# A deformable convolution and a Mamba-style block on one core: the first attention convolution by column halves, and the output's store in four parts

**Profile.** One profiled execution on the slowest core, in us unless ns is written; L12 is line 12 of the kernel. 1 busy time (PEld: TensorE's weight loads), 2 busy tenths in 40 slices (PEclk: granted clock), 3 DMA queues, 4 the chain that ended last, 5 costly groups with the idle time before them and its releaser, 6 DMA issues.

```text
span 16291.1 us, 179969 instructions
## 1 busy us (share of the span) xinstructions
PE 12767.1 (78%) x47232; PEld 7840.2 (48%) x47232; DVE 11114.6 (68%) x12535; ACT 9636.9 (59%) x20979; POOL 5728.3 (35%) x4760
## 2 busy tenths in 40 slices
PE   5777878788787878878778787877878778787835
PEld 4454554545445454554545445454453545545412
DVE  3585875848668485784848758486684857848585
ACT  1375674747657375674756647476574756747433
POOL 6451441514325052350614415143250523516100
PEclk7878778787887978779787787878879687797857
DMA  5442332423334242342423324233341423424100
GB/s 162 117 131 70 115 110 76 130 78 106 89 95 127 61 124 72 113 121 62 133 71 112 107 78 129 77 106 90 97 128 60 127 71 112 119 67 130 54 1 13
DMA packets 662468, 1563.83 MB, mean 96 GB/s; under 512 B 76952, under 2 KB 347484, under 8 KB 650556
## 3 DMA queue, kind: packets, MB, share of 16 engines
q0 software_dynamic: 368640, 1208.25, 25.9%
q1 hardware_dynamic: 289980, 302.80, 6.2%
q10 hardware_dynamic: 2304, 33.56, 0.5%
HBM read 1338.15 MB, written 206.14 MB: 95 GB/s over the span
## 4 chain that ended last, share of the span: by engine, by line
PE 42%; DVE 23%; DVEq 14%; issue 9%; ACT 6%; DMA 2%; POOL 2%; ACTq 1%; SPq 0%; POOLq 0%
PE psum L1253 6%; PE psum L1132 6%; DVEq L897 6%; PE psum L1066 5%; DVE arena L901 4%; PE psum L1262 4%; PE psum L1076 3%; DVEq L889 3%; PE psum L1085 2%; DVE arena L906 2%; DVE arena L868 2%; DVE arena L872 2%; DVE arena L870 2%; DVE arena L923 2%; DVEq L877 2%
## 5 line engine op out<-in xcount | busy, mean ns | idle before, releaser
L636 POOL DMA_INDIRECT gathered<-cell_table,index x2880 | 3243.1, 1126 | 2971.3 <-PE psum L1066 1957.0
L636 POOL DMA_INDIRECT arena<-cell_table,index x1440 | 1992.7, 1384 | 2083.7 <-PE psum L1066 1787.5
L1076 PE MATMUL psum<-samples_t,pack 128*128 128x128 f32 x9216 | 1861.6, 386 | 273.3 <-ACT samples_t L423 273.3
L423 ACT COPY samples_t<-psum 128x384 f32<-128x384 f32 x1536 | 716.7, 467 | 2228.6 <-PE psum L1066 1980.6
L1165 PE MATMUL psum<-arena,pack 32*128 32x512 f32 x1024 | 844.9, 917 | 1463.3 <-DVEq L920 1463.3
L1076 PEld LDWEIGHTS psum<-samples_t,pack 128*128 128x128 f32 x9216 | 1738.0, 291 | 463.2 <-ACT samples_t L423 463.2
L1066 PE MATMUL psum<-pack,gathered 128*128 128x128 f32 x11520 | 1572.5, 296 | 442.2 <-DVE gathered L810 288.2
L1066 PEld LDWEIGHTS psum<-pack,arena 128*128 128x128 f32 x6912 | 1324.8, 216 | 1057.7 <-issue 1056.9
L1066 PE MATMUL psum<-pack,arena 128*128 128x128 f32 x6912 | 1536.9, 408 | 360.6 <-DVE arena L992 241.7
L436 ACT ACTIVATE arena<-arena,weight 128x128 f32<-128x128 f32 x5760 | 1734.5, 390 | 6.9 <-DMA arena<-cell_table,index 6.7
L436 ACT ACTIVATE gathered<-gathered,weight 128x128 f32<-128x128 f32 x5760 | 1730.2, 389 | 1.7 <-DMA gathered<-cell_table,index 1.4
(11 more groups left out here) (164 smaller groups left out, 21064.7 us busy)
## 6 DMA issues: line engine op xcount, KB each, us to landing
cell_table<-arena SPq DMA_DIRECT2D x64, 2112.5 KB
gathered<-cell_table,index POOLq DMA_INDIRECT x2880, 3.8
arena<-in_x SPq DMA_DIRECT2D x16, 2048.0 KB, 7.6
image<-in_x SPq DMA_DIRECT2D x16, 2048.0 KB, 7.8
x_dram<-image SPq DMA_DIRECT2D x16, 2048.0 KB, 10.2
arena<-x_dram SPq DMA_DIRECT2D x16, 2048.0 KB, 7.8
out<-arena ACTq DMA_DIRECT2D x16, 2048.0 KB, 7.2
arena<-cell_table,index POOLq DMA_INDIRECT x1440
```

Source lines behind the costliest of these rows:

```text
L636: pool.indirect_dma_start(gathered[m][:, n * CORNERS * C:(n + 1) * CORNERS * C], None, table, bass.IndirectOffsetOnAxis(ap=index[:, at:at ...
L1076: last = pe.matmul(psum[:, V_BANK, 0:TILE], wt("wconv")[:, n * C:(n + 1) * C], samples_t[:, n, :], start=n == 0, stop=n == TAPS - 1)
```

**Timings so far.**

| what | value |
|---|---|
| median of three runs | 16272.06 us |
| the profiled execution's own time | 16293.11 us |
| its span, first to last instruction | 16291.1 us |
| mean granted TensorE clock | 0.793 of full speed |
| busy, share of the span | PE 78%, DVE 68%, ACT 59%, PEld 48%, POOL 35% |
| line 1253, the first attention convolution | 2304 passes, 1013.6 us busy |
| line 1262, the second | 1536 passes, 661.8 us busy |
| PE's idle time ahead of line 1020 put down to the store | 184.2 us |

**Computes.**

```python
def cab(x, p):                       # channel attention, on the layer-normed image
    t = gelu(conv2d(x, p['cab_w1'], p['cab_b1'], 1), approximate=False)   # 128 -> 42 channels, 3 x 3
    t = conv2d(t, p['cab_w2'], p['cab_b2'], 1)                            # 42 -> 128 channels, 3 x 3
    s = t.mean((2, 3), keepdims=True)
    s = relu(conv2d(s, p['ca_w1'], p['ca_b1'], 0))
    s = sigmoid(conv2d(s, p['ca_w2'], p['ca_b2'], 0))
    return t * s
...
x = inp * p['skip_scale'] + ss2d(layernorm(inp, ...), p)
c = cab(layernorm(x, ...), p)
x = x * p['skip_scale2'] + c          # the output
```

**Patch.** The first convolution is done for two pieces at a time. A tap's stationary operand now holds the 42 channels once. The matmul of an even piece writes to partitions 0 to 41 and that of the odd one to partitions 64 to 105, in alternation, so that they use the lower and the upper half of the array's columns. The number of matmuls and their moving data (512 columns each) are as before. The four banks 0, 1, 4 and 5 take turns (`hidden_bank`). ACT still does two Gelu instructions for a piece, both now from the one copy of the result. TensorE waits for layer-norm pieces and for free banks once a pair, and signals `hidden_done` by 2 at the end of a pair.

The last addition on DVE is done in four instructions of 1024 elements, each followed by a DMA of that quarter, 512 KB, from ACT; the counts of `stored` change with it. TensorE's wait at the head of the loop is taken out; those of ACT and POOL stay.

```diff
+STORES = 4
...
-        cab1 = carve(SCR + L + PAIRS * C, 128, TAPS * CM2)
+        cab1 = carve(SCR + L + PAIRS * C, 128, TAPS * CM)
...
+        def hidden_bank(q):
+            return q // 2 % 2 * 4 + q % 2
...
# ACT
                 for q in range(CH):
                     act.wait_ge(S["hidden_done"], b * CH + q + 1)
-                    act.activation(inner_rows(hidden_v[0:CM, :, :], q), wide(psum[0:CM, q % 2, :]), ACT.Gelu, bias=cab1b[0:CM, 0:1])
-                    act.activation(hidden_v[HALF:CM2, 1 + 8 * q:9 + 8 * q, 0:W], wide(psum[HALF:CM2, q % 2, :]), ACT.Gelu,
-                                   bias=cab1b[HALF:CM2, 0:1]).then_inc(S["hidden_ready"], 1)
+                    half = slice(q % 2 * HALF, q % 2 * HALF + CM)
+                    src = wide(psum[half, hidden_bank(q), :])
+                    act.activation(inner_rows(hidden_v[0:CM, :, :], q), src, ACT.Gelu, bias=cab1b[half, 0:1])
+                    act.activation(hidden_v[HALF:CM2, 1 + 8 * q:9 + 8 * q, 0:W], src, ACT.Gelu,
+                                   bias=cab1b[half, 0:1]).then_inc(S["hidden_ready"], 1)
...
-                act.wait_ge(S["x1_added"], b + 1)
-                own_wait(act)
-                act.dma_start(one_image(out, b), x1).then_inc(S["stored"], 16)
+                for i in range(STORES):
+                    at = slice(i * L // STORES, (i + 1) * L // STORES)
+                    act.wait_ge(S["x1_added"], b * STORES + i + 1)
+                    own_wait(act)
+                    act.dma_start(one_image(out, b)[:, at], x1[:, at]).then_inc(S["stored"], 16)
...
-                    act.wait_ge(S["stored"], 16 * (b + 1))
+                    act.wait_ge(S["stored"], 16 * (b * STORES + 1))
...
# DVE
-                v.scalar_tensor_tensor(x1, branch, pool_sum[:, CH + 1:CH + 2], x1, ALU.mult, ALU.add).then_inc(S["x1_added"], 1)
+                for i in range(STORES):
+                    at = slice(i * L // STORES, (i + 1) * L // STORES)
+                    v.scalar_tensor_tensor(x1[:, at], branch[:, at], pool_sum[:, CH + 1:CH + 2], x1[:, at],
+                                           ALU.mult, ALU.add).then_inc(S["x1_added"], 1)
...
# PE
-                for q in range(CH):
-                    pe.wait_ge(S["ln_ready"], (2 * b + 1) * CH + min(q + 2, CH))
-                    if q >= 2:
-                        pe.wait_ge(S["hidden_ready"], b * CH + q - 1)
+                for p in range(CH // 2):
+                    pe.wait_ge(S["ln_ready"], (2 * b + 1) * CH + min(2 * p + 3, CH))
+                    if p >= 2:
+                        pe.wait_ge(S["hidden_ready"], b * CH + 2 * p - 2)
                     for n in range(TAPS):
-                        last = pe.matmul(psum[0:CM2, q % 2, :], cab1[:, n * CM2:(n + 1) * CM2], tap_rows(padded_v, q, n),
-                                         start=n == 0, stop=n == TAPS - 1)
-                    last.then_inc(S["hidden_done"], 1)
+                        for i in range(2):
+                            q = 2 * p + i
+                            last = pe.matmul(psum[i * HALF:i * HALF + CM, hidden_bank(q), :], cab1[:, n * CM:(n + 1) * CM],
+                                             tap_rows(padded_v, q, n), start=n == 0, stop=n == TAPS - 1)
+                    last.then_inc(S["hidden_done"], 2)
...
                 with pe.Fori(0, B - 1) as b:
-                    pe.wait_ge(S["stored"], 16 * (b + 1))
                     layer1(b, True)
```

More of the change, by code:

```diff
@@ L369, in _ @@
             sp.wait_ge(S["table_ready"], B * 64)
-            sp.wait_ge(S["stored"], 16 * (B + 1))
+            sp.wait_ge(S["stored"], 16 * (B * STORES + 1))
         @block.scalar
@@ L656, in layer1 @@
                 own_wait(pool)
-                pool.wait_ge(S["stored"], 16 * (b + 1))
+                pool.wait_ge(S["stored"], 16 * (b * STORES + 1))
                 own_wait(pool)
@@ L1330, in layout @@
         dtw[:, k, :, k] = a["L1_conv_dt_w"][k].reshape(2, C, R).transpose(0, 2, 1)
-    cab1 = np.zeros((C, TAPS, CM2), np.float32)
-    cab1[..., :CM] = a["L1_conv_cab_w1"].reshape(CM, C, TAPS).transpose(1, 2, 0)
-    cab1[..., HALF:] = cab1[..., :CM]
+    cab1 = a["L1_conv_cab_w1"].reshape(CM, C, TAPS).transpose(1, 2, 0)
     w2 = a["L1_conv_cab_w2"].transpose(1, 2, 3, 0)
```

**Predicted.** PE was taken to bound the first convolution, with the output's store also on the chain of waits. 488 - 5 + 25 + 3 = 511 us off the 16272 us median gave 15761 us, range 15695 to 16020.

**Outcome.** New time over old: 0.9676, so faster.

The changed kernel takes 15742.92 us (median of four runs, 15731.2 to 15757.44) against 16271.64 us for the kernel before beside it; the ratio is 0.9676, with a 95% interval of 0.9659 to 0.9693. The forecast was 15761 us. The profiled execution took 15757.44 us, its span is 15755.4 us: 535.7 us shorter than before.

The account below looks back on a forecast made before the run.

Parts of the forecast that it names:

- full overlap: First convolution: passes on the two column halves run side by side, 31.5 us an image, 488 us off; chance 0.70.
- the clock's share: First convolution: time lost to the lower clock at its head, 22 us in all, left unchanged.
- lag: First convolution: the second half runs one slot behind the first, making 73 slots an image from 72 pairs.
- Passing between whole array and halves: Around the first convolution: the pipeline could run empty twice an image, charged at 5 us in all.
- The hidden weight loads: First convolution: the next pass's weight load, 0.171 us for 106 columns, lies wholly within the running pass.
- the slower rival: First convolution: each of 2304 passes pays openly for its weight load, 263 us, total 16512 us; chance 0.10.
- Half overlap: First convolution: only the middle two of four passes coincide, 46.5 us an image, total 16001 us; chance 0.10.
- The store: Image end: quarter stores and no PE wait gain 25 us over 14 images, plus 3 us at the very end.
- The landing: Output store: all four quarters land 8.6 us after the last addition's start, at 1.53 us each plus 1.1 fixed.
- The three more additions: DVE's last addition split in four: the extra instructions cost between 0.2 and 0.65 us, taken as 0.25.

Follow-up runs that it names:

- The strips' version: The changed kernel with three taps of each piece in the second convolution done for two pieces side by side on separate row strips: 15657.27 us, ratio 0.9619.

**Why the prediction was right, point by point.**

- *The convolution, full overlap, 31.5 us and the clock's share.* Right, and shown by the return to 63.65 us on one half. Expected 488 us off, measured 489.3. Two small errors cancelled: both halves begin at once, so there are 72 slots and no lag; and every image now begins at the lower clock (0.94 or 0.95 in all windows, where three images were at 1.00 before), so that it costs 27 us and not 22. That they cancelled is luck.
- *Passing between whole array and halves, 5 us.* Small, as forecast, and smaller than charged: line 1276 is busy for 663.5 us where line 1262 was for 661.8, 0.1 us an image. The strips' version pays 0.41 us for two passages.
- *The hidden weight loads*, on which the slower rival hung. They are hidden: 118 ns each, two for every 429 ns. By the Trainium skill, "TensorE: Matmul & The Clock Gate", Part 3: Packing small matmuls, a load overlaps running matmuls only where the row group differs, so they should not have been. Measurement decides against that sentence here, for halves as for the whole array; the same section also speaks of loads into a background weight buffer, which no run here tells apart.
- *Half overlap.* It rested on a strict order of issue. The order isn't strict: passes of one half begin up to four passes early, and all 144 of an image go in 72 slots of two.
- *The store, 25 and 3 us.* Right in size at the head and the end: 14 x 1.55 = 22 us, and 11.4 - 8.5 = 2.9 us at the end. My reasons were half right: ACT's wait is the one that counts, as I had written, but PE's removed wait is worth nothing by itself. The landing was mis-sized: ACT could go on 10.1 us after the addition's start, not 8.6. In the last image the quarters did take 2.7 to 3.0 us, near the 2.6 that the sum had for one; why they take 3.4 to 4.7 inside the loop no run shows. The slack between the table load and the end of line 750 was thus 0.3 us, where the sum had 11.3 - 9.9 = 1.4: that the gain held was a near thing. The three more additions cost 4.87 - 4.48 = 0.39 us and not 0.25.
- *What was left out.* 511 us expected, 528.7 us between the medians. The clock in the offset-pixel stage gave 18.9 us of it on 13 images, by the profiled executions; no part of the change was meant to do that, and the sum had put it at nothing. The terms that the sum had came out at 489 us for the convolution, where 488 were forecast, and 25 for the store, where 28 were; the 18 us beyond the forecast are about what that stage gave.

**What to carry to other kernels.**

Where a convolution has few output channels, 42 here, put two pieces of its image on the two halves of the array's columns, in alternation, and not the same result on both: float32 passes ran side by side at 592 ns each as before, though both halves read all 128 partitions. Before an engine's wait is taken out, look for the next engine that waits for the same thing; shortening what is waited for helps them all. Changes of under 0.3% in this kernel were in part those of a clock that fell at another moment in a stage nobody touched, so look there before giving such a change a cause.

**What the runs showed of the hardware that was not expected.**

Passes of one column half are begun up to four passes (two float32 matmuls) ahead of older passes of the other half: 116 slots and 51.9 us at nine taps a block, 84 and 38.4 at four and five, 74 and 33.5 at three, 72 and 32.7 at one. The second is that the same 80 passes with PE never idle take 17.5 to 20.8 us with the granted clock between 0.81 and 0.67.
